# Issuing weight loads from another engine's queue, widening the router products, and moving sample work inside one period

**Profile.** One profiled execution on the slowest core, in us unless ns is written; L12 is line 12 of the kernel. 1 busy time (PEld: TensorE's weight loads), 2 busy tenths in 40 slices (PEclk: granted clock), 3 DMA queues, 4 the chain that ended last, 5 costly groups with the idle time before them and its releaser, 6 DMA issues.

```text
span 717.4 us, 10185 instructions
## 1 busy us (share of the span) xinstructions
PE 677.0 (94%) x3628; PEld 337.8 (47%) x3628; DVE 546.0 (76%) x1201; ACT 418.1 (58%) x538; POOL 162.8 (23%) x244
## 2 busy tenths in 40 slices
PE   4898999999999999999999999989999999999878
PEld 2433433454555555554554555544444444444345
DVE  3687887788888688886788887867498849996274
ACT  2246676855345744557345573375876677767755
POOL 6115244541001220122201221023130221021032
PEclk9999999999999999999999999989999999999989
DMA  7968669424120242302502053131722060300001
GB/s 237 253 162 311 191 212 293 108 46 134 45 74 2 46 133 44 75 2 81 126 17 75 9 130 85 33 89 44 177 60 61 1 177 24 82 2 18 1 15 45
DMA packets 39026, 66.74 MB, mean 93 GB/s; under 512 B 5184, under 2 KB 13888, under 8 KB 38720
## 3 DMA queue, kind: packets, MB, share of 16 engines
q1 hardware_dynamic: 38128, 65.57, 32.9%
q10 hardware_dynamic: 848, 0.53, 0.3%
HBM read 38.29 MB, written 27.26 MB: 91 GB/s over the span
## 4 chain that ended last, share of the span: by engine, by line
PE 79%; ACT 8%; DVE 5%; DMA 3%; issue 3%; SPq 1%; POOL 1%; ACTq 0%; DVEq 0%
PE psO L860 15%; PE psS L822 14%; PE psX L773 8%; PE psT L846 8%; PE psX L923 6%; PE psX L899 4%; PE psX L924 4%; PE psX L925 4%; PE psX L793 3%; ACT pt L1106 3%; PE psX L978 2%; DVE mx L1320 2%; PE psX L879 2%; PE psX L970 2%; DMA qs<-mt 1%
## 5 line engine op out<-in xcount | busy, mean ns | idle before, releaser
L1106 ACT ACTIVATE pt<-psT 128x1024 f32<-128x1024 f32 x250 | 255.6, 1022 | 203.6 <-PE psT L846 201.7
L1320 DVE TENSOR_REDUCE mx<-psS 128x1 f32<-128x512 f32 x512 | 325.3, 681 | 50.8 <-PE psS L822 50.7
L822 PE MATMUL psS<-ks,qs 48*128 48x512 f32 x512 | 142.6, 499 | 2.3 <-DVE mx L1320 2.1
L860 PE MATMUL psO<-pt,vg 128*32 128x512 f32 x1024 | 137.7, 610 | 0.3 <-ACT pt L1106 0.3
L846 PE MATMUL psT<-qs,ks 50*128 50x512 f32 x500 | 111.0, 412 | 4.5 <-DMA qs<-mt 2.5
L822 PEld LDWEIGHTS psS<-ks,qs 48*128 48x128 f32 x512 | 56.6, 184 | 120.9 <-issue 63.3
L1467 DVE SCALAR_TENSOR_TENSOR xs<-psX,coef,xs 128x256 f32<-128x256 f32 x128 | 61.8, 483 | 28.4 <-PE psX L925 24.7
L623 POOL TENSOR_TENSOR parts<-qf,parts 128x512 fp32r<-128x512 f32 x30 | 38.4, 1280 | 110.0 <-ACT parts L1050 110.0
L642 POOL TENSOR_SCALAR lnw<-mv 128x4 f32<-128x4 f32 x14 | 3.2, 227 | 261.5 <-DVE mv L1210 261.5
L846 PEld LDWEIGHTS psT<-qs,ks 50*128 50x128 f32 x500 | 50.3, 186 | 17.3 <-ACT pt L1106 9.3
L923 PE MATMUL psX<-moeh,xh 128*128 128x512 f32 x128 | 58.0, 454 | 0.0
(11 more groups left out here) (143 smaller groups left out, 780.1 us busy)
## 6 DMA issues: line engine op xcount, KB each, us to landing
ks<-kd SPq DMA_DIRECT2D x64, 192.0 KB, 3.8
qs<-qd SPq DMA_DIRECT2D x64, 192.0 KB, 4.7
kd<-parts SPq DMA_DIRECT2D x16, 512.0 KB, 3.0
qd<-parts SPq DMA_DIRECT2D x16, 512.0 KB, 2.7
kd<-parts SPq DMA_DIRECT2D x16, 256.0 KB, 3.5
qd<-parts SPq DMA_DIRECT2D x16, 256.0 KB, 3.4
ctxb<-in_ctxT SPq DMA_DIRECT2D x7, 512.0 KB, 5.1
xs<-in_x SPq DMA_DIRECT2D x4, 512.0 KB, 6.4
```

The costliest lines, as they stand in the source:

```text
L822: mm(psS[:, i % 3, :], qs[at:at + KR, 2 * g + a, k * P:(k + 1) * P], ks[at:at + KR, 2 * g + a, :], start=True, stop=True).then_inc(pe_s, 1)
L860: i = mm(psO[32 * j:32 * j + 32, :], vg[:, p % 2, k, g * GH + j, :], pt[:, s % RING, j, :], start=k == 0, stop=k == NT - 1, tile_position= ...
L1106: a(pt[:, G % RING, 2 * half:2 * half + 2, :], t_home(n("T")), ACT.Exp, scale=SCALE).then_inc(a_exp, 1)
L1320: v.tensor_reduce(mx[:, w // GH % 2, r, col:col + 1], psS[:, i % 3, :], AX.X, ALU.max).then_inc(v_max, 1)
```

**Old kernel.**

| what | value |
|---|---|
| time, median of 3 runs | 719.06 us (718.23 to 720.01) |
| time of the profiled execution | 719.21 us |
| span of its trace | 717.4 us |
| TensorE (PE) busy | 677.0 us, 94% |
| VectorE (DVE) busy | 546.0 us, 76% |
| ScalarE (ACT) busy | 418.1 us, 58% |
| mean granted TensorE clock | 0.986 of full |
| TensorE's share of the chain that ended last | 79% |

**Task.**

```python
x = x + tanh(g_xattn[0]) * xattn0(layernorm(x), ctx)      # 16 heads of width 16, softmax over 512 keys
x = x + tanh(g_ffn[0])   * moe(layernorm(x))
x = x + tanh(g_xattn[1]) * xattn1(layernorm(x), ctx)
x = x + tanh(g_ffn[1])   * bitffn(layernorm(x))           # 256 -> 1024 -> 256, gelu between

def moe(tokens):
    logits = einsum('bsh,eh->bse', tokens, router_w) + router_b    # 8 columns per token
    top_p, top_i = top_k(softmax(logits), 2)
    w = top_p / (sum(top_p) + 1e-10)
    y_all = einsum('nh,ehd->ned', tokens, expert_weights)
    return sum over the two chosen experts of w * y_all
```

**Patch.** Three parts. The `LD` items of ten weights are issued by ScalarE instead of SyncE, at the same places in the table (`bo`, `x2` and `x3` stay with SyncE). The router's products read their eight weight columns sixteen times through a broadcast, so that each writes 128 columns instead of 8, and the reader takes the first eight of each 128. In period 5 (`p == B + 1`) the layer norm of the second-layer sample moves from slots 3 and 4 to 6 and 8, and both its transposes from 5 and 6 to 9.

```diff
         if p == B + 1:
-            put(p, 3, ("LNN", (0, p - 2, 0, 2)))
-            put(p, 4, ("LNN", (0, p - 2, 2, 4)))
-            pair(p, 5, "XT")
+            put(p, 6, ("LNN", (0, p - 2, 0, 2)))
+            put(p, 8, ("LNN", (0, p - 2, 2, 4)))
+            pair(p, 9, "XT", step=0)
             pair(p, 10, "SPLIT", "Q", B + p - 2, step=4)
         pair(p, 4, "OT", step=0)
         pair(p, 6, "OP", l, b, step=2)
...
@@ SyncE, later(what)
-                elif what == "v1":
-                    load(wv[1][:], weight(Wv[1]), c_v[1])
-                    load(bvb[:, 1, :], rows(bv[1], D), c_vb[1])
-                elif what == "k1":
-                    load(wk[1][:], weight(Wk[1]), c_k[1])
-                    load(bkc[:, 1, :], bk[1], c_kb[1])
...
@@ TensorE, router()
-                        i = mm(o[:, t * NE:(t + 1) * NE], xnt[:, k, t * P:(t + 1) * P], rwt[:, k, :],
+                        i = mm(o[:, t * P:(t + 1) * P].rearrange("p (r e) -> p r e", e=NE),
+                               xnt[:, k, t * P:(t + 1) * P], rwt[:, k:k + 1, :].to_broadcast([P, P // NE, NE]),
                                start=k == 0, stop=k == NC - 1)
...
@@ ScalarE
+            def later(what):
+                if what == "v1":
+                    load(wv[1][:], weight(Wv[1]), c_v[1])
+                    load(bvb[:, 1, :], rows(bv[1], D), c_vb[1])
+                elif what == "k1":
+                    load(wk[1][:], weight(Wk[1]), c_k[1])
+                    load(bkc[:, 1, :], bk[1], c_kb[1])
...
+                elif what == "w1":
+                    load(hh[:, 0:2, :], weight(w1), c_raw)
+                elif what == "w2":
+                    load(hh[:, 2:4, :].rearrange("p a (b o) -> p (a b) o", o=D), weight(w2), c_raw)
...
-            walk({"INIT": init, "SPLIT": split, "XT": xt, "T": exps, "OE": oe, "MT": mt_, "OT": ot, "REXP": router,
+            walk({"INIT": init, "LD": later, "SPLIT": split, "XT": xt, "T": exps, "OE": oe, "MT": mt_, "OT": ot, "REXP": router,
...
@@ VectorE, router1()
-                v.tensor_tensor(lg, o[:, 0:NT * NE].rearrange("p (t e) -> p t e", e=NE),
+                v.tensor_tensor(lg, o.rearrange("p (t q) -> p t q", t=NT)[:, :, 0:NE],
```

More of the change, by code:

```diff
@@ L507, in later @@
                     load(xs[:, b], tokens(x, b), d_x[b])
-                elif what == "v1":
-                    load(wv[1][:], weight(Wv[1]), c_v[1])
-                    load(bvb[:, 1, :], rows(bv[1], D), c_vb[1])
-                elif what == "k1":
-                    load(wk[1][:], weight(Wk[1]), c_k[1])
-                    load(bkc[:, 1, :], bk[1], c_kb[1])
-                elif what == "q1":
-                    load(wq[1][:], weight(Wq[1]), c_q[1])
-                    load(bqc[:, 1, :], bq[1], c_qb[1])
                 elif what == "bo":
@@ L519, in later @@
                         load(bob[:, l, :], rows(bo[l], D), c_bo)
[L520 to L532, removed]
             def ctx_load(p):
@@ L1034, in init @@
                 a(gt[:], gate[:], ACT.Tanh).then_inc(c_tanh, 1)
+            def later(what):
[5 more added lines that the diff above has]
+                    load(bkc[:, 1, :], bk[1], c_kb[1])
+                elif what == "q1":
+                    load(wq[1][:], weight(Wq[1]), c_q[1])
+                    load(bqc[:, 1, :], bq[1], c_qb[1])
+                elif what == "o":
+                    for l in range(L):
+                        load(wo[l][:], weight(Wo[l]), c_o)
+                elif what == "rt":
+                    load(rwt[:], weight(rw), c_rt)
+                    load(rbb[:], rows(rb, NE), c_rt)
+                elif what in ("moe0", "moe1"):
+                    c = int(what[3])
+                    load(moe[:, c, :], ew[c * P:(c + 1) * P, :], c_moe)
+                elif what == "w1":
+                    load(hh[:, 0:2, :], weight(w1), c_raw)
+                elif what == "w2":
+                    load(hh[:, 2:4, :].rearrange("p a (b o) -> p (a b) o", o=D), weight(w2), c_raw)
             def split(what, p, c):
```

**After the run.** New time over old: 0.9958, so close to no change.

The change takes 0.42% off: the ratio to the kernel before is 0.9958, with a 95% interval of 0.9941 to 0.9975.

A forecast was written before the change was run, and what follows sets the result against it. TensorE, busy 94% of the span, was taken to bound the kernel. The terms -3 + 1 (router) - 3.5 (period 5) - 2 + 1.5 (loads) summed to -6 us, so 713 us, range 708 to 719.

The forecast's parts named there:

- The router: Router products: 128 columns cost at most 2 us in all, 1 us counted; 3 us back from clock drops behind them.
- Period 5: Layer norm moved beside output projections: about 1.5 us of TensorE's wait for `ont` goes, and 2 us of lower clock.
- The loads: Weight loads moved from SyncE to ScalarE: 2 us won over period 0, against 1.5 us charged for ScalarE's issue time.
- perhaps 2 us over period 0: SyncE's queue: `bkc` load held it 1.83 us ahead of `qs<-mt`, TensorE waited 1.4 us; that goes, perhaps 2 us.
- 1.5 us of TensorE waiting: ScalarE issuing loads between its exponentials: TensorE waits for those exponentials, charged at 1.5 us.
- The way to end slower: ScalarE: a dozen issues of about a microsecond delay exponentials, costing 8 us; clock falls elsewhere; 723 us; chance of slower 0.13.

**Why the prediction was right in direction and wrong on the loads and in size.**

The prediction was 713 us, 6 us below 719; the fall measured was 2.7 us by the medians of 20 runs each (719.43 to 716.7), or 0.42%. The main cause of the missing 3 us is the weight loads: started from ScalarE's queue, they made the kernel 2 to 3 us slower, where the forecast had them gain 0.5 us. The other two groups of terms, the router and period 5, held: with these two alone and the loads left on SyncE the kernel went from 719.3 to 714.5 us, 4.8 us less against 5.5 us forecast.

Where the time went can be read by stage, since all kernels pass the same marks. `xit` is the input that ScalarE writes for the quantised linear layers. The table gives the us from one mark to the next in one profiled execution of each:

| stage | before | full change | loads back on SyncE | loads on ScalarE, behind the stores | loads alone on ScalarE |
|---|---|---|---|---|---|
| to the first router product | 156.9 | 162.1 | 159.8 | 156.2 | 160.7 |
| from there to the last router product | 257.5 | 255.1 | 255.1 | 255.2 | 258.0 |
| from there to the first `xit` in period 5 | 94.0 | 89.7 | 89.7 | 89.7 | 93.6 |
| from there to the end | 209.0 | 208.9 | 209.1 | 207.6 | 207.8 |

The first row is the least sure of the four: up to that mark the kernel before and the one with the loads back on SyncE do the same work in the same order, and yet they differ by 2.9 us. So the price of the loads is taken from the medians below and not from this row. By the next two rows the router and period 5 gave 6.7 us, of which the medians show 4.8 us; a loss in period 0 such as that of 2.9 us would account for the difference, which is argued and not shown.

**The router: forecast 2 us less, measured 2.4 us.** Eight-column products were taken to be paced by their weights, and 128 columns to cost at most 0.5 us a router; sixteen products took 2.05 us in place of 1.95. The clock behind them no longer fell (0.59 and 0.67 before, 1.00 after), and the stage that holds what follows three of the four routers shortened by 2.3 to 2.4 us in every kernel with the wide products.

**Period 5: forecast 3.5 us less, measured 4.3 us.** With the layer norm out of its way, TensorE's wait for `ont` went from 1.8 to 0.6 us and the clock behind it from 0.69 to 1.00.

**The loads: forecast 0.5 us less, measured 2 to 3 us more.** This step failed: "perhaps 2 us over period 0" was to be won by freeing SyncE's queue, against a charge of "1.5 us of TensorE waiting" for ScalarE's issue time. Measured by medians, the kernel with the loads on ScalarE took 716.7 us and with the loads back on SyncE 714.5 us, 2.2 us apart (their intervals overlap a little); the kernel before took 2.9 us more with the loads on ScalarE and nothing else changed. The first half came: TensorE's waits for the rows of maxima (`qs<-mt`, reloaded through SyncE's queue), 2.5 us in two between 45 and 135 us, are gone after the change. The charge was sought in the wrong place. Issue time on ScalarE costs nothing that shows: with the loads back on SyncE and as many small transfers issued by ScalarE the kernel took 714.7 us, without these 714.5 us. What the forecast left out is that a load in another queue starts at another time. SyncE issued the megabyte of `w2` behind the stores of a projection part; ScalarE reaches the same slot 1.5 us before those stores are issued. The last of them then took 8.1 us to land where it had taken 6.3, ScalarE, whose next part needs the stored buffer, stood 2.3 us, TensorE 2.4 us behind ScalarE, and the clock then fell to 0.50. In the kernel before that store had landed only some 0.2 us ahead of its need, so there was no slack for a later landing. The same happened at 108 us behind both `wo` loads: TensorE stood 1.9 us and the clock fell to 0.62 on the mean of four us.

That this is the main cause, two runs show. The loads on ScalarE alone, without the other two parts, make the kernel 2.9 us slower (722.2 against 719.3 us, ratio 1.0012 to 1.0062), with both stands and the falls of the clock behind them. And with all loads left on ScalarE but `w2`, `k1` and `wo` started behind the stores, the store lands in 4.1 us, both stands are gone, and the kernel takes 711.1 us (ratio 0.9863 to 0.9915 to the kernel before). That is also below the 714.5 us with the loads on SyncE; the waits for `qs<-mt` are then nearly gone too (0.6 us against 2.8 us), which would explain it, though no run separates that. Which of the three moves gave how much was not tried.

The Trainium skill, page "DMA: Bandwidth & Descriptors", section "Issuing engines are not separate DMA queues", says that transfers started by different engines run on the same 16 DMA engines and interleave there. The trace agrees: the store went through SyncE's queue and the load through ScalarE's, and yet the store took 8.1 us with the load ahead of it and 4.1 us with the load behind it.

Of the 5.2 us that the profiled execution lost before the first router, about 2 are TensorE idle (in the first 160 us it was busy 140.0 us, against 141.9 before). The other 3 us or so are put down to the lower clock behind the two stands: between 60 and 120 us, 0.17 x 20 + 0.09 x 20 = 5.2 us of full clock are missing that were there before, which is more than enough, as part of that time TensorE stood anyway. The idle time grew by less than the two stands' 2.4 and 1.9 us; the waits for `qs<-mt`, 2.5 us, had gone. How often the clock falls varies between executions: with the full change the mean clock of the 20 runs lies between 0.981 and 0.998, and the times between 720.49 and 713.16 us. The profiled execution had 0.988.

**The way to end slower** that the prediction named was ScalarE stopped by a dozen issues of about a microsecond each. They took 0.33 to 0.59 us each, and the same number of small transfers, with 6.7 us of issue time in all, cost nothing that can be seen (714.7 against 714.5 us).

**What to carry to other kernels.**

Moving a load to another engine's queue moves its start, and the transfers that something waits for share the DMA engines with it: look up what is stored or reloaded within a few microseconds of the new start, and who waits for that. Place big loads that nobody needs soon directly behind such stores, not ahead of them. Where the granted clock falls after a wait, price the slower work behind it as well: here some 3 us behind two stands of 4.3 us together. And look for new waits of that kind in the stage into which work was moved.

**What the runs showed of the hardware.**

The issue time of the same load was shorter on ScalarE's queue: 0.39 us for each of the two loads of a megabyte into `hh`, against 0.74 and 1.31 us on SyncE's, and 0.57 against 1.83 us for `bkc`. It isn't fixed by the queue: in the kernel that starts them behind the stores, the two `wo` loads took 2.00 us to issue on ScalarE, against 1.01 us in the full change.

Widening the router's products from 8 to 128 streamed columns was nearly free (1.95 to 2.05 us for sixteen). The clock fell behind two of the four narrow routers of the kernel before (the second and the third), behind two of the four in the kernel with the loads alone on ScalarE (the first and the fourth), and behind none of the sixteen wide ones in the four profiles that had them.
